# Expert FFN products as three fp32r passes on split operands, in place of plain fp32 products

## What was changed

Every operand of the expert products is split in two fp32r parts: hi is ScalarE's copy of the raw value to fp32r, lo is raw minus hi. A product a @ b becomes hi@hi + hi@lo + lo@hi, three fp32r products that accumulate in one PSUM bank. The turned rows and hidden block are split tile by tile (hi by ScalarE, lo by VectorE). The shared expert's weights are split in three pieces during attention (hi by ScalarE, lo by GpSimd), the eight experts' weights in 24 pieces in tiles 0 to 8 (hi by ScalarE, lo by VectorE). The 341 columns become 342.

```diff
+HIDP = HID + 1
-UPC = 2 * KT * HID
+UPC = 2 * KT * HIDP
...
-        w_all = sb("w_all", [P, NEXP * WC], f32, ffn)
-        hid = sb("hid", [P, NHC, P], f32, ffn)
+        w_all_hi = sb("w_all_hi", [P, NEXP * WC], f32r, ffn)
+        w_raw = sb("w_raw", [P, NEXP * WC], f32, raw_experts)
+        w_all_lo = sb("w_all_lo", [P, NEXP * WC], f32r, ffn)
+        hid_hi = sb("hid_hi", [P, NHC, P], f32r, ffn)
+        hid_lo = sb("hid_lo", [P, NHC, P], f32r, ffn)
...
+            def low_weights(p):                                    # GpSimd, attention turns n = 2, 3, 4, u = 1
+                pool.wait_ge(w_hi_ready, p + 1)
+                pool.tensor_tensor(piece(0, p, 2), piece(0, p, 0), piece(0, p, 1).bitcast(f32), ALU.subtract
+                                   ).then_inc(w_lo_ready, 1)
...
+            def round_weights(e, p):                               # ScalarE
+                act.wait_ge(w_in[e], weights_count(e))
+                act.activation(piece(e, p, 1), piece(e, p, 0), ACT.Copy).then_inc(w_hi_ready, 1)
...
+                if u == 3 and 1 <= n <= PIECES:
+                    round_weights(0, n - 1)
...
             for i in range(TILES + 1):
                 if i < TILES:
                     silu(i)
                 if i + 1 < TILES:
-                    keep_turned(i + 1)
+                    round_rows(i + 1)
                 if 0 <= i - 1 < TILES:
-                    keep_hidden(i - 1)
+                    round_hidden(i - 1)
+                if i == 0:
+                    for b in range(B):
+                        act.wait_ge(h2_kept[b], 16)
+                if i < NEXP:
+                    for p in range(PIECES):
+                        round_weights(NEXP - i, p)
...
                 for kt in range(KT):                               # up(i, base, side)
-                    last = mm(bank(n, slice(0, HID)), hT2[i % 2][:, kt, :], base((side * KT + kt) * HID, HID, P),
-                              kt == 0, kt == KT - 1)
+                    at = (side * KT + kt) * HIDP
+                    mm(o, hi[:, kt, :], base(0, at, HIDP, P), kt == 0, False)
+                    mm(o, hi[:, kt, :], base(1, at, HIDP, P), False, False)
+                if side == 0:
+                    pe.wait_ge(hT_lo_done, i + 1)
+                for kt in range(KT):
+                    at = (side * KT + kt) * HIDP
+                    last = mm(o, lo[:, kt, :], base(0, at, HIDP, P), False, kt == KT - 1)
...
                 for c in range(NHC):                               # down(i, base)
-                    last = mm(bank(4, slice(0, E)), hid[0:HCS[c], c, :], base(UPC + c * E, E, HCS[c]),
-                              c == 0, c == NHC - 1)
+                    mm(o, hid_hi[0:HCS[c], c, :], base(0, UPC + c * E, E, HCS[c]), c == 0, False)
+                    mm(o, hid_hi[0:HCS[c], c, :], base(1, UPC + c * E, E, HCS[c]), False, False)
+                pe.wait_ge(hid_lo_done, i + 1)
+                for c in range(NHC):
+                    last = mm(o, hid_lo[0:HCS[c], c, :], base(0, UPC + c * E, E, HCS[c]), False, c == NHC - 1)
...
+            rows_low(0)                                            # VectorE
             for i in range(TILES + 2):
+                if i + 1 < TILES:
+                    rows_low(i + 1)
                 if 0 <= i - 2:
                     scale_y(i - 2)
+                if 0 <= i - 1 < TILES:
+                    hidden_low(i - 1)
                 if i < TILES:
                     product(i)
+                if 1 <= i <= NEXP:
+                    for p in range(PIECES):
+                        low_weights(NEXP + 1 - i, p)
                 if i in (2, 3, 4):
                     order_rows(i - 2)
```

More of the change, by code:

```diff
@@ L87, in build @@
         x_sb = sb("x_sb", [P, TOK // P, E], f32)
-        w_shared = sb("w_shared", [P, WC], f32)
+        raw_shared = ctx.enter_context(ExitStack())
+        w_raw_shared = sb("w_raw_shared", [P, WC], f32, raw_shared)
+        raw_shared.close()
+        w_shared_lo = sb("w_shared_lo", [P, WC], f32r)
+        w_shared_hi = sb("w_shared_hi", [P, WC], f32r)
         gb_bc = sb("gb_bc", [P, B, E], f32)
@@ L165, in build @@
         rows = sb("rows", [P, ROWBUFS, RW], f32, turned)
-        hT2 = [sb(f"hT2{i}", [P, KT, P], f32, turned) for i in range(2)]
-        sil = sb("sil", [P, HID], f32, turned)
-        hh = sb("hh", [P, HID], f32, turned)
+        hT_hi = [sb(f"hT_hi{i}", [P, KT, P], f32r, turned) for i in range(2)]
+        hT_lo = [sb(f"hT_lo{i}", [P, KT, P], f32r, turned) for i in range(2)]
+        sil = sb("sil", [P, HIDP], f32, turned)
+        hh = sb("hh", [P, HIDP], f32, turned)
         turned.close()
@@ L176, in build @@
         beginning.close()
-        sb("turned_space", [P, ROWBUFS * RW + 2 + 2 * KT * P + 2 * HID + 14], f32)
+        sb("turned_space", [P, ROWBUFS * RW + 2 + 4 * KT * P + 2 * HIDP + 8], f32)
         finishing = ctx.enter_context(ExitStack())
@@ L183, in build @@
         ffn = ctx.enter_context(ExitStack())
-        sb("second_norm_space", [P, 2 * B * E + 4 * B * E + 2 * NB * E + B * KT * E + 2 * KT * T + 1024], f32, ffn)
-        w_all = sb("w_all", [P, NEXP * WC], f32, ffn)
-        hid = sb("hid", [P, NHC, P], f32, ffn)
+        w_all_hi = sb("w_all_hi", [P, NEXP * WC], f32r, ffn)
+        raw_experts = ffn.enter_context(ExitStack())
+        w_raw = sb("w_raw", [P, NEXP * WC], f32, raw_experts)
+        raw_experts.close()
+        w_all_lo = sb("w_all_lo", [P, NEXP * WC], f32r, ffn)
+        hid_hi = sb("hid_hi", [P, NHC, P], f32r, ffn)
+        hid_lo = sb("hid_lo", [P, NHC, P], f32r, ffn)
         y_sb = [sb(f"y_sb{i}", [P, E], f32, ffn) for i in range(3)]
@@ L266, in build @@
         row_got = [sem(f"row_got{i}") for i in range(ROWBUFS)]
-        rows_t, hT2_done = sem("rows_t"), sem("hT2_done")
+        raw_set, w_hi_ready, w_lo_ready = sem("raw_set"), sem("w_hi_ready"), sem("w_lo_ready")
+        rows_t, hT_hi_done, hT_lo_done = sem("rows_t"), sem("hT_hi_done"), sem("hT_lo_done")
         u_mm, v3_mm, sil_done, hh_done, hh_t = (sem(n) for n in ("u_mm", "v3_mm", "sil_done", "hh_done", "hh_t"))
-        hid_done, y_mm = sem("hid_done"), sem("y_mm")
+        hid_hi_done, hid_lo_done, y_mm = sem("hid_hi_done"), sem("hid_lo_done"), sem("y_mm")
         y_scaled, y_added, out_ready, out_sent = (sem(n) for n in ("y_scaled", "y_added", "out_ready", "out_sent"))
@@ L310, in weights_of, with piece @@
         def weights_of(e):
-            return w_shared[:, :] if e == 0 else w_all[:, (e - 1) * WC:e * WC]
+            return w_raw_shared[:, :] if e == 0 else w_raw[:, (e - 1) * WC:e * WC]
+        PIECES = 3
+        def piece(e, p, part):
+            at = max(e - 1, 0) * WC + p * UPC // 2
+            rows, cols = (slice(0, P), slice(at, at + UPC // 2)) if p < 2 else (slice(0, HC), slice(at, at + NHC * E))
+            return (((w_raw_shared, w_shared_hi, w_shared_lo) if e == 0 else (w_raw, w_all_hi, w_all_lo))[part])[rows, cols]
         def weights_count(e):
-            return 16 * (2 + (e * HID + HID - 1) // P - e * HID // P + 1)
+            return 16 * (2 + (e * HID + HIDP - 1) // P - e * HID // P + 1)
         block = ctx.enter_context(nc.Block())
@@ L329, in weights @@
                 mine = weights_of(e)
-                for t in range(e * HID // P, (e * HID + HID - 1) // P + 1):
-                    first, last = max(e * HID, t * P), min(e * HID + HID, t * P + P)
-                    sp.dma_start(mine[:, 0:UPC].rearrange("p (s n) -> p s n", n=HID)[:, :, first - e * HID:last - e * HID],
+                for t in range(e * HID // P, (e * HID + HIDP - 1) // P + 1):
+                    first, last = max(e * HID, t * P), min(e * HID + HIDP, t * P + P)
+                    sp.dma_start(mine[:, 0:UPC].rearrange("p (s n) -> p s n", n=HIDP)[:, :, first - e * HID:last - e * HID],
                                  wff[t, :, 0:2 * KT * P].rearrange("p (s n) -> p s n", n=P)
@@ L518, in _ @@
                 cut_future(u, u)
+            def low_weights(p):
+                pool.wait_ge(w_hi_ready, p + 1)
+                pool.tensor_tensor(piece(0, p, 2), piece(0, p, 0), piece(0, p, 1).bitcast(f32), ALU.subtract
+                                   ).then_inc(w_lo_ready, 1)
             def turn(n, u):
+                if u == 1 and 2 <= n <= PIECES + 1:
+                    low_weights(n - 2)
                 scale_heads(n * UNROLL + (u - 2))
@@ L711, in _, with round_rows @@
                         stage(slot - late)
-            def keep_turned(i):
+            def round_rows(i):
                 act.wait_ge(rows_t, i + 1)
@@ L716, in keep_turned @@
                     act.wait_ge(v3_mm, i - 1)
-                act.activation(hT2[i % 2][:, :, :], bank(0, slice(0, KT * P)).rearrange("p (k t) -> p k t", t=P),
-                               ACT.Copy).then_inc(hT2_done, 1)
+                act.activation(hT_hi[i % 2][:, :, :], bank(0, slice(0, KT * P)).rearrange("p (k t) -> p k t", t=P),
```

(59 more changed lines are left out.)

## The program it belongs to

```python
def _L0_ffn_ref(x, sw1, sw2, sw3, ew1, ew2, ew3, wr):      # E = 8 experts, K = 2, H = 341
    shared = silu(x @ sw1.T) * (x @ sw3.T) @ sw2.T
    top_p, top_i = top_k(softmax(x @ wr.T), K)             # then divided by their sum
    gates = sum(one_hot(top_i, E) * top_p[..., None], axis=-2)
    u = einsum('bsd,ehd->bseh', x, ew1)
    v = einsum('bsd,ehd->bseh', x, ew3)
    eo = einsum('bseh,edh->bsed', silu(u) * v, ew2)
    return shared + einsum('bsed,bse->bsd', eo, gates)
```

## The kernel as it stood

| what | value |
|---|---|
| median of 3 runs | 710.96 us (710.88 to 712.38) |
| the profiled execution, its time / its span | 712.41 us / 710.6 us |
| TensorE (PE) busy, whole span | 625.3 us, 88% |
| VectorE / ScalarE / GpSimd busy, whole span | 435.6 / 320.5 / 270.7 us |
| mean granted TensorE clock | 0.933 |
| 420 to 456 us (second norm, logits): PE busy, clock | 24.04 of 36 us, 0.71 |
| 456 to 505 us (first shared tiles): PE busy, VectorE busy, clock | 43.65 and 24.75 of 49 us, 0.90 |
| 530 to 550 us (expert tiles): PE, VectorE, ScalarE, GpSimd busy, clock | 20.00, 6.10, 6.10, 9.62 of 20 us, 1.00 |
| gather of a routed tile's rows, issue to landing | 3.4 us median, 39 times |

### One profiled run, no edit

One profiled execution on the slowest core, in us unless ns is written; L12 is line 12 of the kernel. 1 busy time (PEld: TensorE's weight loads), 2 busy tenths in 40 slices (PEclk: granted clock), 3 DMA queues, 4 the chain that ended last, 5 costly groups with the idle time before them and its releaser, 6 DMA issues.

```text
span 710.6 us, 11839 instructions
## 1 busy us (share of the span) xinstructions
PE 625.3 (88%) x4125; PEld 386.0 (54%) x4125; DVE 435.6 (61%) x995; ACT 320.5 (45%) x590; POOL 270.7 (38%) x421
## 2 busy tenths in 40 slices
PE   2793767999999999999999876498999999999992
PEld 2451332544545544454454466376777677777772
DVE  5552852889898888888887668637222232223326
ACT  0351033777777777777777511132222232223230
POOL 5200010555555555555555630011334444444422
PEclk9997655999999999999999988599999999999997
DMA  9034281111111111111110069920112222223229
GB/s 299 13 115 160 79 235 43 53 53 51 51 52 45 50 45 50 51 53 52 53 53 2 2 152 269 216 39 9 44 54 94 89 92 89 92 89 104 86 72 303
DMA packets 56410, 63.13 MB, mean 89 GB/s; under 512 B 15316, under 2 KB 47452, under 8 KB 56353
## 3 DMA queue, kind: packets, MB, share of 16 engines
q1 hardware_dynamic: 47840, 43.43, 21.6%
q0 software_dynamic: 4992, 14.47, 6.6%
q10 hardware_dynamic: 3520, 4.49, 1.8%
HBM read 46.73 MB, written 16.15 MB: 88 GB/s over the span
## 4 chain that ended last, share of the span: by engine, by line
PE 71%; DVE 15%; DMA 6%; SPq 4%; issue 2%; ACT 1%; POOL 1%; DVEq 0%; ACTq 0%; POOLq 0%
PE ps L839 48%; PE ps L890 11%; DVE mx L1241 5%; PE ps L1068 2%; PE ps L896 2%; PE ps L1046 2%; DMA k_parts<-qk_part 1%; PE ps L863 1%; DVE xn L1160 1%; DMA gb_bc<-mod_rows 1%; SPq L348 1%; DVE bst L1136 1%; DMA q_x<-max_T 1%; DVE xn L1152 1%; DVE xn L1156 1%
## 5 line engine op out<-in xcount | busy, mean ns | idle before, releaser
L637 ACT ACTIVATE probs<-ps 128x512 f32<-128x512 f32 x320 | 185.8, 595 | 88.4 <-PE ps L839 79.0
L1241 DVE TENSOR_REDUCE mx<-ps 128x4 f32<-128x512 f32 (+2 forms) x192 | 192.1, 1041 | 44.4 <-PE ps L839 44.4
L839 PE MATMUL ps<-q_x,k_x 75*128 75x384 bf16 (+3 forms) x512 | 120.0, 309 | 11.3 <-DMA q_x<-max_T 10.4
L839 PE MATMUL ps<-k_x,q_x 72*128 72x384 bf16 (+3 forms) x512 | 107.2, 313 | 3.4 <-DVE mx L1241 1.2
L839 PE MATMUL ps<-w_all,hT 128*128 x312 | 96.2, 450 | 0.0
L890 PE MATMUL ps<-probs,v_all 128*32 128x512 f32 (+3 forms) x1024 | 90.1, 449 | 0.0
L508 POOL TENSOR_TENSOR o_ss<-o_ss,minus_half 128x8 f32<-128x8 f32 x32 | 52.5, 1641 | 79.8 <-DVE o_ss L1279 79.8
L502 POOL TENSOR_SCALAR_AFFINE_SELECT probs<-probs 128x512 f32<-128x512 f32 x128 | 78.7, 625 | 0.0
L724 ACT ACTIVATE sil<-ps 128x341 f32<-128x341 f32 x55 | 25.1, 457 | 105.3 <-PE ps L839 105.3
L559 POOL DMA_INDIRECT y_rows<-y_sb,to_row x39 | 39.0, 1001 | 82.3 <-DVE y_sb L1448 82.3
L839 PEld LDWEIGHTS ps<-q_x,k_x 75*128 75x128 bf16 x512 | 39.8, 99 | 54.0 <-ACT probs L637 32.5
(11 more groups left out here) (167 smaller groups left out, 794.0 us busy)
## 6 DMA issues: line engine op xcount, KB each, us to landing
q_x<-q_parts SPq DMA_DIRECT2D x32, 288.0 KB
k_x<-k_parts SPq DMA_DIRECT2D x32, 144.0 KB
y_in<-y_rows SPq DMA_DIRECT2D x8, 512.0 KB, 7.4
w_all<-wff_in SPq DMA_DIRECT2D x13, 256.0 KB
q_parts<-qk_part SPq DMA_DIRECT2D x24, 128.0 KB
w_all<-wff_in SPq DMA_DIRECT2D x8, 336.0 KB
x_sb<-x_in SPq DMA_DIRECT2D x4, 512.0 KB, 7.2
h_rows<-gb_bc SPq DMA_DIRECT2D x4, 512.0 KB, 6.3
```

The source lines that it names most:

```text
L637: act.activation(probs[par][:, k, :], bank(ring(f"S{k}")), ACT.Exp).then_inc(exp_done, 1)
L839: return pe.matmul(o, lhsT, rhs, start=start, stop=stop, skip_group_check=True)
L1241: return dve.tensor_reduce(mx[:, n, c], src, AX.X, ALU.max).then_inc(max_done, 1)
```

## Expected

The prediction took the gather loop to bound the expert tiles and VectorE to delay the first twelve; its terms summed to 711 - 21 + 14 + 1.5 = 705.5 us, predicted 706 us, range 690 to 724.

## Timing with the edit

New time over old: 1.0052, so slower.

The changed kernel takes 713.99 us (median of 20 runs) where the kernel before takes 710.6 us (20 runs): 3.4 us or 0.5% longer. One of the changed kernel's runs was in a slower state (723.62 us); over the others the times are 1.0052 times as long, 95% interval 1.0033 to 1.0071.

A forecast was written before the change was run, and what follows sets the result against it.

The forecast's parts named there:

- The price of a pass: FFN tiles on TensorE: an fp32r pass costs half a plain fp32 instruction, 0.144 or 0.108 us, 3.25 us a tile.
- The gather loop: Expert tiles: scaling y to turning gathered rows, about 5.6 us, limits the period to 3.7 us; 21 us gained with shared tiles.
- VectorE in the first twelve tiles: Tiles 0 to 8 need about 53 us of VectorE with 24 weight subtractions; tile 12 starts 12 to 15 us later.
- The pieces in attention: Splitting the shared expert's weights in three pieces on ScalarE and GpSimd during attention costs 1 to 2 us.
- The way to the other side: FFN tiles: unhidden fp32r weight loads, passes 150 ns or more, period 3.9 to 4.0 us, lower clock: 722 us; slower 0.40.

## Looking back

### Why the prediction was wrong

Forecast was a gain of 5 us, to 706 us; the kernel became 3.4 us slower (713.99 against 710.6 us, 1.0052, interval 1.0033 to 1.0071). The main cause of the outcome is that the three passes took 0.62 us off TensorE's work in a tile (4.15 to 3.53 us), but the expert tiles could shorten by only 0.23 us, from 4.19 to 3.96 us, because the loop from y scaled to the next rows gathered then set the period. The 10 us won there and in the last shared tiles are less than the 14 us that splitting the weights costs ahead of them. With GpSimd issuing the gather ahead of the scatter, and nothing else changed, the period was 3.52 us and the kernel took 696.7 us, 0.9805 of the kernel before (0.977 to 0.9841); the same exchange in the plain fp32 kernel gave 0.9988 (0.9969 to 1.0006).

**The price of a pass** was taken as half a plain fp32 instruction, 144 and 108 ns, 3.25 us a tile. It measured 158 and 120 ns, 3.53 us. The mechanism held, the size was 0.28 us low; it was not the limit in expert tiles.

**The gather loop** was named as the limit, rightly, with a period of 3.7 us and 21 us gained over all. The term mis-sized is the loop: two periods were to hold 5.6 + 0.6 + 1.0 + 0.2 = 7.4 us. The chain of waits shows 7.66 us: from scaled to turned 5.4 to 5.5 us with one of the quicker landings (3.3 us), scaling and its hand-over about 0.6, the down product 1.18, and the turn 0.44, because a loop passes through the whole latency of the two turning matmuls and not through their spacing of 0.22 us. Landings of up to 4.9 us come on top, and a loop has no slack for them: 150.5 / 38 = 3.96 us. The gain was 8.9 us over these 38 periods, 1.2 us in the last tiles and 1.4 us in the two tiles' time between the start of the first routed tile and its y, 11.5 us in place of 21. This is the step that failed most.

**VectorE in the first twelve tiles** was forecast to need about 53 us for tiles 0 to 8 and to start the first routed tile 12 to 15 us later. The mechanism is shown: with the 24 subtractions left out, the time from the first turning of rows to the first scaling of a routed y was 60.3 us in place of 75.8, and the kernel took 699.78 us, 0.9835 (0.9787 to 0.9883). The size was too high. The turning of rows that follows VectorE's last subtraction for weights came 60.0 us after the first (461.1 to 521.1 us), in the kernel before 49.3 us (458.2 to 507.5), so 10.7 us later. From there on a tile took 3.53 us in place of 4.15, and the delay shrank to 9.5 us at the turning within the first routed tile (67.1 us after the first in place of 57.6) and to 8.1 us at its y. The prediction took TensorE as never idle in these tiles; in the kernel before it already waited 2.6 us for VectorE's ordering of the rows, and its 49.3 us are more than eleven tiles of 4.15, 45.7 us, so a part of VectorE's load was already paid for. The terms named (24.8 + 21.5 + nine times 1.0) also add up to 55 and not 53 us, and VectorE was busy for 49.5 of the 60.0 us. How these divide the rest of the miss was not tested.

**The pieces in attention** were forecast at 1 to 2 us and cost 5.9 us (290.1 us in place of 284.2). This step failed for its mechanism: GpSimd's own time was counted, but not that VectorE stands still beside it. A 128 x 16 product of two SBUF operands took 1.65 us beside GpSimd's subtraction and 0.175 us otherwise, TensorE waited 1.2 to 1.4 us three times, and the granted clock was 0.91 from 260 to 280 us, behind the third. With the three subtractions left out, attention took 284.2 us again and the kernel 707.69 us, 0.9972 (0.9946 to 0.9997). The Trainium skill, "SBUF — State Buffer", section "SBUF: two separate sides", says that VectorE and GpSimd share a port pair which one of them holds for its whole instruction, and that a VectorE operation with two SBUF inputs is shut out by a GpSimd operation that reads SBUF; the 1.65 us against 0.175 us agree.

**The way to the other side** was that fp32r weight loads do not hide, so that a pass takes 150 ns or more and a period 3.9 to 4.0 us, with a falling clock, 722 us. The pass (158 ns) and the period (3.96 us) came, but not for that reason. A pass went by its columns, 158 ns for 342 and 120 ns for 256, while the weight loads recorded beside them were 187 to 190 ns for both. The period was the gather loop's, as the same passes ran at 3.52 us a tile with the gather issued first. The clock fell too: from the first turning of rows to the first routed y it was 0.85, in the kernel before 0.94. With the 24 subtractions left out it was 0.93, so its fall was a consequence of TensorE waiting for VectorE.

By the measured stages the sum is 711 - 10.1 + 8.1 + 5.9 = 714.9 us, beside the measured 713.99. Against the forecast sum of 705.5 us, the loop missed by 9.5 us and the pieces in attention by 4.4 us to the slow side, and VectorE by 4.5 us to the fast side (14 forecast, 9.5 at the first routed tile).

### What to carry to other kernels

When TensorE's work in a loop shrinks, follow the loop that refills its buffers once around, with every latency and not the spacings, and divide by the iterations it spans: that quotient is the new floor, and the order of two DMA issues on one queue engine can be worth more than the faster passes (here 17 us). Preparing operands is not free where the preparing engine feeds the bottleneck, and an instruction on an idle engine can hold up one that works for the bottleneck (here 1.65 us in place of 0.175 us for a VectorE product beside GpSimd's subtraction). When the clock of two kernels is compared, take windows from the same instruction and not from the same microsecond.

### What the runs showed of the hardware that was not expected

- GpSimd's fp32 subtraction with both inputs in SBUF (128 x 684, 1.62 us) blocked VectorE's 128 x 16 product of two SBUF operands for its whole length (1.65 us in place of 0.175 us); the VectorE product of PSUM and SBUF behind it took its usual 0.42 us, but GpSimd had ended by then, so no run shows whether a PSUM operand avoids the block.
- The same kind of subtraction took 0.86 us on VectorE and 1.62 us on GpSimd, and ScalarE's copy of such a piece to fp32r 0.77 us.
- A wait of TensorE of 1.4 us within steady attention was followed by a granted clock of 0.91 over 260 to 280 us in one kernel and by 1.00 in another (with the gather ahead of the scatter, where 220 to 240 us had the 0.91). Each of the three traces with these waits has one such stretch, so which wait the clock falls behind moves between executions.
- An fp32r pass of 342 columns takes 158 ns and of 256 columns 120 ns back to back, with a weight load of about 189 ns recorded for each. The passes follow each other faster than the recorded length of a load, so that length is not what a pass costs.
